# Second feed forward product ahead of the attention output product in the steady bodies of an audio tower

## The chip, the cores and the metric

The kernel runs on one core of one Trainium2 chip. The metric is device time in microseconds (us), from launch to end. PE is TensorE, DVE is VectorE, ACT is ScalarE, POOL is GpSimd, SP is SyncE.

## The reference

For 16 sequences of 375 steps with 256 features, all in float32:

- `h` = a linear layer over three time shifts (0, 3, 6) of the input; 369 steps remain.
- `h += Wo(gelu(gate) * scan)`: a layer norm of `h` feeds an input product of 768 columns (384 gate, 384 `u`); `u` goes through a causal convolution of 4 taps; a second product of `u` gives a forget gate and an input gate, which make the decay and the input of a linear recurrence `h = a*h + x` over time; the recurrence's output times the gelu of the gate goes through `Wo` (384 to 256). This last product is "the attention output product".
- `h += W2(gelu(W1(norm(h))))` with binarised weights (sign times a mean magnitude), 256 to 1024 to 256. The product with `W2` is "the second feed forward product".

## The kernel before

One sequence is one step of a software pipeline. In body `i` each engine works on sequence `i` (gates, recurrence, attention output), on sequence `i-1` (the feed forward part) and on sequence `i+1` (token layer, norm, input product, convolution). Time is cut in 3 tiles of 123 steps where time lies on partitions. Every float32 operand is split into a high and a low part, so a product is 3 matmuls (2 where the weight is a sign). Each engine has its own instruction stream in an order that is written out by hand; engines meet through counting semaphores. Bodies 0, 1, 14 and 15 are written out, bodies 2 to 13 are a loop of pairs. Bodies 1 to 14 run through the lines that the change touches.

PSUM has 8 banks and all are shared by several products, so the waits in the code are as much about banks as about data.

The order on PE in a body 2 to 14 (helpers in capitals): `C_forget(i)`, `C_input(i)` (27 matmuls of 370 columns each, the two gates), transposes of `xn2` of `i-1`, `A(i+1)` (token layer), `E(i-1, 0)` (first feed forward product), transposes of `xn1`, `E(i-1, 1)`, `B(i+1)` (input product, 36 matmuls), `D(i)` (attention output, 27 matmuls of 256 columns), `F(i-1)` (second feed forward product, 48 matmuls of 256 columns). All matmuls of these helpers but the transposes are recorded at line 971.

What the two products wait for:

- `D` writes banks 5, 6, 4. Its tiles wait for `y_lo` (the low part of the attention's state, DVE line 791), for the last feed forward gelus, and its third tile for the first gelu of the gate of `i+1` (bank 4).
- `F` writes banks 2 and 3. Its first wait is for all three gelus of the gate of `i+1`, which sit in banks 2, 3 and 4:

```python
                if exists(n + 2):
                    pe.wait_ge(gate_ready, 3 * (n + 2) + 3)
                for k, (a, b) in enumerate(parts(n)):
                    pe.wait_ge(g_lo, 2 * n + k + 1)
```

  Then part 0 (6 of 8 chunks of two tiles, 24 matmuls) waits for the first low part of the hidden layer, part 1 for the second (both DVE line 801).

ACT can start those gate gelus (line 463) only when all of `B` has ended (`gi_done`), and its order there is: one gelu, the three last taps of the convolution (line 455), the two other gelus, the high part of the hidden layer's second part (line 532).

On DVE the end of a body is: `y_low`, `ffn_low(i-1, 0)`, one convolution tap, `ffn_low(i-1, 1)`, two taps, `u_low(i+1)` (line 756, which releases the next `C_forget`), then `add_att(i, p)` (the residual adds, line 808, and the statistics of the norm), `norm` (line 715, gives `xn2`) and `scale_ffn(i-1)` (line 819, which empties banks 2 and 3). The next body's `C_input` waits for the residual adds (banks 5, 6, 4), and its transposes of `xn2` wait for `scale_ffn` (banks 2, 3) and for `norm`. Body 15 has an order of its own: there the transposes come after the first third of `C_input`. On POOL, `residual(i)` (line 307, the reciprocal root of the norm, and line 319) and `finish(i-1)` (line 378) use what `add_att` and `scale_ffn` give; SP stores the result.

Of the kernel before, what the change touches and what calls it, by code (L numbers as in the profile page):

```python
# [82 lines left out]
def need(eng, sem, value):  # L83

    if isinstance(value, int) and value <= 0:
        return
    eng.wait_ge(sem, value)
# [17 lines left out]
def at(i, k):  # L105

    return isinstance(i, int) and i == k


def tower(nc, xT, wtokT, wiT, wgT, woT, w1T, w2T, params, rows, out):  # L110
    with ExitStack() as ctx:
# [99 lines left out]
        def raw(a):  # L211

            return a.bitcast(F32)
# [17 lines left out]
        def exists(i):  # L231

            return not isinstance(i, int) or 0 <= i < NSEQ
# [389 lines left out]
        def _(dve):  # L623
# [129 lines left out]
            def u_low(n, chunks=range(KH)):  # L753
                for c in chunks:
                    dve.wait_ge(u_hi, 3 * n + c + 1)
                    dve.tensor_tensor(u_l[:, c, 0:T], uc[:, c], raw(u_h[:, c, 0:T]), ALU.subtract).then_inc(u_lo, 1)  # L756
# [46 lines left out]
            def add_att(n, p):  # L803

                banks = BANK_ATT_LAST if at(n, NSEQ - 1) else BANK_ATT
                for t in range(NT):
                    dve.wait_ge(att_done, 3 * n + t + 1)
                    dve.tensor_tensor(h[0:TT, p, t], h[0:TT, p, t], ps[0:TT, banks[t], 0:DIM],  # L808
                                      ALU.add).then_inc(h2_ready, 1)
                for t in range(NT):  # L810
                    dve.wait_ge(h2_ready, 3 * n + t + 1)
                    dve.bn_stats(stats[1][0:TT, t], h[0:TT, p, t]).then_inc(bn_ready[1], 1)  # L812
                moments(n, 1)

            def scale_ffn(n):
                dve.wait_ge(ffn_done, n + 1)
                need(dve, out_ready, n)
                for t in range(NT):
                    ins = dve.tensor_tensor(ffn_s[0:TT, t], ffn_tile(n, t), alpha2[0:TT, :], ALU.mult)  # L819
                ins.then_inc(ffn_scaled, 1)  # L820
# [87 lines left out]
            def body(i, p):  # L908
                if at(i, 0):
                    return first(i, p)  # L910
                if at(i, NSEQ - 1):
                    return last(i, p)
                input_term(i)
                if at(i, 1):
                    add_att(0, 0)
                    norm(0, 0, 1, xn2, xn2_ready, t2_done)
                    dve.wait_ge(xn2_ready, NT)
                    add_tok(2, 0, (0, 1))
                    xb_low(0)
                    add_tok(2, 0, (2,))  # L920
                else:
                    xb_low(i - 1)
                    add_tok(i + 1, 1 - p)
                moments(i + 1, 0)
                scale_input(i, 0, 2)
                norm(i + 1, 1 - p, 0, xn1, xn1_ready, t1_done)
                scale_input(i, 2, 3)
                recur(i, range(0, 1))
                xa_low(i + 1, BANK_T1)
                recur(i, range(1, KH))  # L930
                gated(i, p)
                y_low(i)
                ffn_low(i - 1, 0)
                conv(i + 1, (1,))
                ffn_low(i - 1, 1)
                conv(i + 1, (2, 3))
                u_low(i + 1)
                add_att(i, p)
                norm(i, p, 1, xn2, xn2_ready, t2_done)
                scale_ffn(i - 1)  # L940

            steps(dve, body)
            n = NSEQ - 1
# [23 lines left out]
        def _(pe):  # L967
# [68 lines left out]
            def B(n, prev):  # L1036

                for m in range(2 * KH):

                    held = {2: 5, 3: 3, 4: 4, 5: 2}  # L1040
                    if exists(prev) and m in held:
                        pe.wait_ge(g_ready, 8 * prev + held[m] + 1)
                    if at(n, 0) and m < KH:
                        pe.wait_ge(h_ready, NT + m + 1)
                    if at(n, 1) and m in (0, 1, 2, 5):

                        pe.wait_ge(tanh_ready, 6 if m == 5 else m + 3)
                    bank = BANK_U[m] if m < KH else BANK_GATE[m - KH]
                    f0 = HID + m * P if m < KH else (m - KH) * P
                    for k in range(KX):  # L1050
                        wh, wl = wi_h[:, k, f0:f0 + P], wi_l[:, k, f0:f0 + P]
                        if m == 0:
                            pe.wait_ge(xa_lo, 2 * n + k + 1)
                        ins = split_product(ps[:, bank, 0:TP], [(wh, xa_h[:, k]), (wl, xa_h[:, k]), (wh, xa_l[:, k])],
                                            k == 0, k == KX - 1)
                    ins.then_inc(gi_done, 1)
# [37 lines left out]
            def D(n, prev):  # L1094

                banks = BANK_ATT_LAST if at(n, NSEQ - 1) else BANK_ATT
                for t in range(NT):
                    if at(n, 0):
                        pe.wait_ge(tanh_ready, 6 + (1, 2, 6)[t])
                    elif at(n, NSEQ - 1):  # L1100
                        pe.wait_ge(g_ready, 8 * prev + t + 1)
                        if t == 0:
                            busy(banks[0], KEEP_WARM)
                    elif t < 2:
                        pe.wait_ge(g_ready, 8 * prev + 7 + t)
                    else:
                        pe.wait_ge(gate_ready, 3 * (n + 1) + 1)
                    for k in range(KH):
                        if t == 0 and (k == 0 or at(n, NSEQ - 1)):
                            pe.wait_ge(y_lo, n + 1 + k)  # L1110
                        yh, yl = (y[:, k, t * TT:(t + 1) * TT] for y in (y_h, y_l))
                        ins = split_product(ps[0:TT, banks[t], 0:DIM],
                                            [(yh, wo_h[:, k]), (yh, wo_l[:, k]), (yl, wo_h[:, k])],
                                            k == 0, k == KH - 1)
                    ins.then_inc(att_done, 1)
# [83 lines left out]
            def body(i, p):  # L1199
                if at(i, 0):  # L1200
                    C_forget(0)
                    pe.wait_ge(gate_ready, 3)
                    transposes(1, xn1, xn1_ready, BANK_T1_SECOND, t1_done)
                    C_input(0)
                    B(1, -1)
                    return
                if at(i, NSEQ - 1):

                    C_forget(i)
                    C_input(i, [KH])  # L1210
                    pe.wait_ge(ffn_scaled, i - 1)
                    transposes(i - 1, xn2, xn2_ready, BANK_T2, t2_done)
                    C_input(i, [KH + 1, KH + 2])
                    for part in range(len(parts(i - 1))):
                        E(i - 1, part)
                    D(i, i - 1)
                    F_last(i - 1, range(0, 3))

                    transposes(i, xn2, xn2_ready, BANK_T2_LAST, t2_done)
                    F_last(i - 1, range(3, 4))  # L1220
                    return
                C_forget(i)
                C_input(i)
                if at(i, 1):

                    pe.wait_ge(consts_ready, 3)
                    pe.wait_ge(folded, 4)
                    pe.wait_ge(gate_ready, 6)
                    for c in range(KF):
                        ins = pe.matmul(ps[:, BANK_ALPHA[0], 2 * c:2 * c + 2], stage_a[:, c * P:(c + 1) * P],  # L1230
                                        ones[:, 0:2], start=True, stop=True)
                    ins.then_inc(alpha_sum, 1)
                    pe.matmul(ps[:, BANK_ALPHA[1], 0:DIM], ones[:, :], stage_b[:, 0:DIM], start=True,
                              stop=True).then_inc(alpha_sum, 1)
                    pe.wait_ge(w_lo, 3)
                    D(0, -1)
                    A(2)
                    pe.wait_ge(alpha_ready, 2)
                    transposes(0, xn2, xn2_ready, BANK_T2, t2_done)
                else:  # L1240
                    pe.wait_ge(ffn_scaled, i - 1)
                    transposes(i - 1, xn2, xn2_ready, BANK_T2, t2_done)
                    A(i + 1)
                E(i - 1, 0)
                transposes(i + 1, xn1, xn1_ready, BANK_T1, t1_done)
                E(i - 1, 1)
                B(i + 1, i - 1)
                D(i, i - 1)
                F(i - 1)

            steps(pe, body)
            n = NSEQ - 1
# [40 lines left out]
```

## Time and profile before

| | us |
|---|---|
| three runs | 666.43, 667.52, 667.87 |
| median | 667.52 |
| span of the profiled execution (first to last instruction) | 664.0 |
| PE busy | 627.4 |
| DVE busy | 510.0 |
| ACT busy | 430.4 |
| POOL busy | 176.7 |

The profiled execution's own time is its span of 664.0 us; the runs hold some 3.5 us around the span besides. Busy time of PE counts overlapping matmuls once.

### The profile page before, as it was taken

The page shows a single profiled execution, that of the slowest core. Times are in us where ns is not written, and L with a number is a line of the kernel's source. Part 1 is how long each engine was busy: PE and PEld are TensorE (multiplying, and loading weights), DVE is VectorE, ACT ScalarE, POOL GpSimd, SP SyncE. Part 2 cuts the span into 40 slices and gives each one's busy share as a digit, 9 for nine tenths or more (in the row PEclk, how much of TensorE's full clock was granted, in tenths as well). Part 3 has the DMA queues.
Part 4 walks back from the last instruction along what each step waited for, and adds up shares of the span by engine and source line. Part 5 has one row for each costly group of instructions (what it writes and reads, how often), then busy time and mean ns, then how long its engine had stood idle before and what let it go on. Part 6 is the DMA issues. An engine that isn't in the chain of part 4 may idle for free.

```text
span 664.0 us, 11728 instructions
## 1 busy us (share of the span) xinstructions
PE 627.4 (94%) x4272; PEld 614.5 (93%) x4272; DVE 510.0 (77%) x987; ACT 430.4 (65%) x636; POOL 176.7 (27%) x140
## 2 busy tenths in 40 slices
PE   7767899999999999999999999999999999999785
PEld 7757799999999999999999999999999999999785
DVE  5898778687696858777786868768786868778774
ACT  5144777684848577584858668484867758485733
POOL 4498031214031131204022121303113120401231
PEclk8887899999999999999999999999999999999989
DMA  7300000100101010100101010000101010000001
GB/s 292 135 0 1 0 1 1 41 8 11 37 1 46 0 46 0 32 14 0 46 0 46 0 42 4 25 21 0 46 0 46 0 34 12 1 22 1 24 0 47
DMA packets 9579, 17.99 MB, mean 27 GB/s; under 512 B 582, under 2 KB 6486, under 8 KB 9174
## 3 DMA queue, kind: packets, MB, share of 16 engines
q1 hardware_dynamic: 9270, 17.43, 8.0%
q10 hardware_dynamic: 288, 0.28, 0.2%
q8 instruction: 13, 0.21, 0.1%
q14 instruction: 8, 0.07, 0.0%
HBM read 11.67 MB, written 6.05 MB: 27 GB/s over the span
## 4 chain that ended last, share of the span: by engine, by line
issue 40%; DVE 27%; PE 11%; POOL 9%; ACT 3%; DVEq 0%; POOLq 0%; ACTq 0%
PE ps L971 11%; POOL rstd L307 5%; DVE xn L715 5%; DVE uc L736 5%; DVE g_l L801 3%; ACT g_h L532 2%; DVE state L781 2%; POOL x_l L302 2%; DVE ffn_s L819 2%; POOL outb L378 2%; DVE u_l L756 2%; DVE state L787 1%; DVE stats L812 1%; DVE h L808 1%; DVE xa_l L721 1%
## 5 line engine op out<-in xcount | busy, mean ns | idle before, releaser
L971 PE MATMUL ps<-u_h,wg_h 128*128 128x370 f32 x288 | 98.4, 342 | 7.6 <-DVE u_l L756 7.6
L971 PE MATMUL ps<-u_h,wg_l 128*128 128x370 f32 x288 | 98.5, 342 | 0.0
L971 PE MATMUL ps<-u_l,wg_h 128*128 128x370 f32 x288 | 97.3, 338 | 0.0
L307 POOL TENSOR_TENSOR rstd<-var_eps,mhalf 123x3 f32<-123x3 f32 x32 | 36.8, 1148 | 227.4 <-DVE var_eps L707 227.4
L971 PE MATMUL ps<-w_sign,g_h 128*123 128x256 f32 x384 | 92.2, 282 | 0.0
L971 PE MATMUL ps<-w_sign,g_l 128*123 128x256 f32 x384 | 91.7, 281 | 0.0
L971 PE MATMUL ps<-xb_h,w_sign 128*128 128x370 f32 x256 | 86.5, 338 | 1.1 <-DVE xb_l L767 1.1
L715 DVE TENSOR_SCALAR xn<-h,mean,rstd 123x256 f32<-123x256 f32 x96 | 66.4, 747 | 26.8 <-POOL rstd L307 26.8
L971 PE MATMUL ps<-xb_l,w_sign 128*128 128x370 f32 x256 | 84.9, 332 | 0.0
L302 POOL TENSOR_TENSOR x_l<-x_raw,x_h 128x750 fp32r<-128x750 f32 x15 | 31.0, 2069 | 200.9 <-ACT x_h L430 200.9
L971 PE MATMUL ps<-tok_wh,x_h 128*123 128x256 f32 x270 | 76.0, 287 | 2.5 <-ACT tok_wh L417 2.5
L736 DVE SCALAR_TENSOR_TENSOR uc<-ps,par,uc 128x368 f32<-128x368 f32 (+2 forms) x144 | 77.0, 594 | 1.2 <-ACT uc L455 0.8
L525 ACT ACTIVATE g<-ps,par,alpha 128x369 f32<-128x369 f32 x128 | 74.4, 669 | 1.6 <-PE ps L971 1.4
L971 PE MATMUL ps<-tok_wl,x_h 128*123 128x256 f32 x270 | 75.0, 284 | 0.0
L971 PE MATMUL ps<-tok_wh,x_l 128*123 128x256 f32 x270 | 74.5, 281 | 0.0
L971 PEld LDWEIGHTS ps<-w_sign,g_l 128*123 128x123 f32 x384 | 70.7, 184 | 0.0
L971 PEld LDWEIGHTS ps<-w_sign,g_h 128*123 128x123 f32 x384 | 70.5, 184 | 0.0
L971 PE MATMUL ps<-xa_h,wi_h 128*128 128x370 f32 x192 | 65.3, 340 | 1.0 <-ACT state L481 0.2
L481 ACT ACTIVATE decay<-ps,half_bg 128x369 f32<-128x369 f32 x48 | 27.2, 571 | 57.3 <-PE ps L971 57.3
L971 PEld LDWEIGHTS ps<-u_h,wg_h 128*128 128x128 f32 x288 | 55.8, 194 | 8.7 <-DVE u_l L756 7.6
L971 PE MATMUL ps<-xa_h,wi_l 128*128 128x370 f32 x192 | 63.8, 332 | 0.0
L971 PE MATMUL ps<-xa_l,wi_h 128*128 128x370 f32 x192 | 63.6, 331 | 0.0
(130 smaller groups left out, 1618.9 us busy)
## 6 DMA issues: line engine op xcount, KB each, us to landing
x_raw<-xT SPq DMA_DIRECT2D x16, 375.0 KB, 8.7
out<-outb SPq DMA_DIRECT2D x15, 369.0 KB
g<-wgT SPq DMA_DIRECT2D x1, 1152.0 KB, 10.7
stage_a<-w1T SPq DMA_DIRECT2D x1, 1024.0 KB, 6.1
stage_b<-w2T SPq DMA_DIRECT2D x1, 1024.0 KB, 4.7
stage_a<-wtokT SPq DMA_DIRECT2D x2, 384.0 KB, 6.4
stage_b<-wiT SPq DMA_DIRECT2D x1, 768.0 KB, 8.5
g<-woT SPq DMA_DIRECT2D x1, 384.0 KB, 2.9
```

What stands on the lines that cost most here:

```text
L302: pool.tensor_tensor(lo, x_raw[:, p], raw(hi), ALU.subtract).then_inc(x_split, 1)
L307: pool.tensor_tensor(rstd[which][0:TT, :], var_eps[which][0:TT, :], mhalf[0:TT, :], ALU.pow).then_inc(rstd_ready[which], 1)
L378: pool.tensor_tensor(outb[0:TT, p], outb[0:TT, p], ffn_s[0:TT], ALU.add).then_inc(out_ready, 1)
L481: act.activation(dst, ps[:, fg_banks(n)[m], 0:T], ACT.Tanh, scale=0.5, bias=half_bg[:, m:m + 1]).then_inc(tanh_ready, 1)
L525: act.activation(g[:, c], ps[:, e_banks(n)[c], 0:T], ACT.Gelu, scale=alpha1[:, c:c + 1], bias=par[:, S_B1 + c:S_B1 + c + 1]).then_inc(g_re ...
L532: act.activation(g_h[:, a:b], g[:, a:b], ACT.Copy).then_inc(g_hi, 1)
L715: dve.tensor_scalar(xn[0:TT, t], h[0:TT, p, t], mean[which][0:TT, t:t + 1], rstd[which][0:TT, t:t + 1], ALU.subtract, ALU.mult).then_inc(r ...
L736: dve.scalar_tensor_tensor(out=uc[:, c, d:T], in0=ps[:, BANK_U[c], 0:T - d], scalar=par[:, w:w + 1], in1=uc[:, c, d:T], op0=ALU.mult, op1= ...
L756: dve.tensor_tensor(u_l[:, c, 0:T], uc[:, c], raw(u_h[:, c, 0:T]), ALU.subtract).then_inc(u_lo, 1)
L781: dve.tensor_tensor_scan(state[:, c], decay[:, c], state[:, c], 0.0, ALU.mult, ALU.add).then_inc(scanned, 1)
L801: dve.tensor_tensor(g_l[:, a:b], g[:, a:b], raw(g_h[:, a:b]), ALU.subtract).then_inc(g_lo, 1)
L971: ins = pe.matmul(acc, a, b, start=(first and k == 0), stop=(last and k == len(pairs) - 1))
```

## The change

In bodies 1 to 14, PE issues `F(i-1)` ahead of `D(i)`, and DVE runs `scale_ffn(i-1)` ahead of `add_att(i)` and `norm(i)`. No instruction is added or removed, and no wait inside the helpers is changed.

```diff
@@ DVE body
                 u_low(i + 1)
+                scale_ffn(i - 1)
                 add_att(i, p)
                 norm(i, p, 1, xn2, xn2_ready, t2_done)
-                scale_ffn(i - 1)
@@ PE body
                 E(i - 1, 1)
                 B(i + 1, i - 1)
+                F(i - 1)
                 D(i, i - 1)
-                F(i - 1)
```

## Rows read from the trace of the kernel before

**Rows 1.** The page: busy time by engine.

```profile
PE 627.4 (94%) x4272; PEld 614.5 (93%) x4272; DVE 510.0 (77%) x987; ACT 430.4 (65%) x636; POOL 176.7 (27%) x140
```

**Rows 2.** Windows, one steady body: length, busy by engine, PE clock, DMA.

```profile
280.00:318.00 38.00, 37.94 (x267) 37.40 (x266) 29.21 (x60) 26.55 (x40) 8.60 (x7) 1.00 0.08 22
```

**Rows 3.** Timeline of PE around one `D` and `F`: start, duration, operation.

```profile
295.79 0.33 PE L971 MATMUL ps<-xa_l,wi_h 128*128 128x370 f32 x1
295.96 0.28 PE L971 MATMUL ps<-wo_h,y_h 128*123 128x256 f32 x1
...
299.15 0.31 PE L971 MATMUL ps<-w_sign,g_h 128*123 128x256 f32 x1
...
304.88 0.33 PE L971 MATMUL ps<-u_h,wg_h 128*128 128x370 f32 x1
```

**Rows 4.** Timeline of ACT, the same stretch.

```profile
296.16 0.48 ACT L463 ACTIVATE gate<-ps 128x369 f32<-128x369 f32 x1
296.53 1.75 ACT L455 ACTIVATE uc<-ps,par 128x369 f32<-128x369 f32 x3
298.16 0.86 ACT L463 ACTIVATE gate<-ps 128x369 f32<-128x369 f32 x2
298.88 0.85 ACT L532 ACTIVATE g_h<-g 128x738 fp32r<-128x738 f32 x1
```

**Rows 5.** Timeline of DVE, the same stretch; in brackets idle before and its releaser.

```profile
296.26 2.47 DVE L801 TENSOR_TENSOR g_l<-g,g_h 128x2214 fp32r<-128x2214 f32 x1 [0.63 <-ACT g_h L532]
...
300.17 0.92 DVE L801 TENSOR_TENSOR g_l<-g,g_h 128x738 fp32r<-128x738 f32 x1
...
304.05 1.45 DVE L756 TENSOR_TENSOR u_l<-uc,u_h 128x369 fp32r<-128x369 f32 x3
305.40 1.08 DVE L808 TENSOR_TENSOR h<-h,ps 123x256 f32<-123x256 f32 x3
...
309.26 2.31 DVE L715 TENSOR_SCALAR xn<-h,mean,rstd 123x256 f32<-123x256 f32 x3 [0.97 <-POOL rstd L307]
311.50 1.07 DVE L819 TENSOR_TENSOR ffn_s<-ps,alpha 123x256 f32<-123x256 f32 x3
```

**Rows 6.** Timeline of PE, its next transposes of `xn2`.

```profile
314.12 0.79 PE L1031 MATMUL ps<-ident,xn 123*128 123x123 f32 x6
```

**Rows 7.** Timeline of PE after an idle stretch early on.

```profile
69.50 0.43 PE L971 MATMUL ps<-u_h,wg_h 128*128 128x370 f32 x1 [3.32 <-DVE u_l L756]
69.77 0.33 PE L971 MATMUL ps<-u_h,wg_l 128*128 128x370 f32 x1
...
71.18 0.51 PE L971 MATMUL ps<-u_h,wg_l 128*128 128x370 f32 x1
71.49 0.51 PE L971 MATMUL ps<-u_l,wg_h 128*128 128x370 f32 x1
```

**Rows 8.** Timeline of PE, three more idle stretches.

```profile
52.91 0.67 PE L1031 MATMUL ps<-ident,xn 123*128 123x123 f32 x2 [4.15 <-DVE xn L715]
...
615.22 0.85 PE L1031 MATMUL ps<-ident,xn 123*128 123x123 f32 x6 [1.44 <-DVE ffn_s L819]
...
630.75 0.57 PE L971 MATMUL ps<-wo_h,y_h 128*123 128x256 f32 x1 [3.24 <-DVE y_l L886]
```

**Rows 9.** Windows of PE: length, busy, granted clock, DMA.

```profile
49.84:56.66 6.82, 3.75 (x13) 0.50 0.01 2
...
70.32:73.73 3.41, 3.41 (x12) 0.50 0.00 0
...
613.00:617.00 4.00, 2.56 (x18) 1.00 0.00 0
...
630.11:636.93 6.82, 5.16 (x21) 0.50 0.00 0
```

**Rows 10.** Timelines of POOL and ACT in body 15.

```profile
625.43 1.87 POOL L357 TENSOR_TENSOR g_l<-g,g_h 128x738 fp32r<-128x738 f32 x1 [8.12 <-ACT g_h L532]
...
628.15 0.64 ACT L525 ACTIVATE g<-ps,par,alpha 128x369 f32<-128x369 f32 x1
```

## The prediction

> **What bounds the kernel now.** I read the page first: PE is busy for 627.4 of 664.0 us, no other engine above 77% [rows 1]. Then windows over one steady body: PE has work for 37.94 of 38.00 us, at a granted clock of 1.00 (2.4 GHz), while DVE and ACT have 29 and 27 [rows 2]. Then PE's timeline at the end of a body: the last matmul of `B` is issued at 295.79, `D` starts at 295.96, `F` at 299.15, the next body's `C_forget` at 304.88, each right behind the last [rows 3]. So in the steady bodies PE's issue is the bound, and any time for which it issues nothing lengthens the body by as much, unless a later wait of PE shrinks; in these bodies it has none to shrink.
>
> Then ACT and DVE in the same stretch, to see when `F` is allowed to start. `F` needs three gate gelus. The first starts at 296.16, when `B` has just ended (295.79 + 0.33 = 296.12); then come three last taps from 296.53 and the other two gelus from 298.16 to 298.16 + 0.86 = 299.02 [rows 4]. `F` also needs the low part of six chunks, which DVE writes from 296.26 to 298.73 [rows 5]. Both are done by 299.02; `F` starts at 299.15. The 3.19 us of `D` (299.15 - 295.96) cover this wait almost exactly. The same holds in all 14 bodies that the change touches (1 to 14): the distance from `D`'s start to `F`'s is 3.19 or 3.20 in each.
>
> **The change part by part.** Nothing is added or removed, so all of it is order.
>
> *PE: `F` ahead of `D`.* After `B`, PE stands at `F`'s first wait. What releases it doesn't depend on `D`: the gelu chain starts when `B` ends and ACT is free, and the low part waits on ACT's copy. So the release stays at 299.02 on this clock, and with 0.06 for the signal `F` starts at 299.08; that is an estimate between 0 and 0.13, the distance at which `F` followed the gelus before (299.15). PE loses 299.08 - 295.96 = 3.12 us of issue per body. Queued behind the wait are the 48 matmuls of `F`, then the 27 of `D`, which were ready, then the next `C_forget`. `F`'s second part waits for DVE's second low part, at 300.17 + 0.92 = 301.09 [rows 5]; 24 matmuls at 0.119 apart bring PE there at about 301.9, so it does not stall twice (margin 0.8 us).
>
> Starting again after an idle stretch costs a little: at 69.50 the second matmul came 0.27 us after the first [rows 7], where 0.17 is the rule (295.79 to 295.96) [rows 3]: 0.10 more.
>
> *The clock.* The idle time, seen as the profile counts it, is 299.08 - 296.12 = 3.0 us. The trace of before holds six idle stretches of PE of 1.8 to 4.2 us, and each is followed, or overlapped at its end, by a stretch at 0.50 (1.2 GHz); three of them are shown: 3.32 us before 69.50, 4.15 before 52.91, 3.24 before 630.75 [rows 7, 8], with the low stretches 70.32 to 73.73, 49.84 to 56.66 and 630.11 to 636.93 [rows 9]. After a gap of 1.44 us the clock stayed at 1.00 [rows 8, 9]. A gap of 3.0 is among those that cost. The price: in the low stretch matmuls of 370 columns come 0.31 apart (71.18, 71.49) [rows 7] against 0.17, so 0.445 of the time is lost: 1.5 us of 3.41. In four of the six cases the fall came 0.5 to 0.9 us after the gap, and the whole 1.5 is paid; at 630.11 it came 0.64 before the gap's end, so (3.41 - 0.64) x 0.445 = 1.23; at 49.84 it came 3.07 before, 0.15. The two long low stretches held a further wait or a longer gap; I count one of 3.41 each. Mean: (4 x 1.52 + 1.23 + 0.15) / 6 = 1.24 us per body, an estimate. Bounds: 0 (no fall) and 1.5, or 1.5 twice if the low state lasts as in the two long ones.
>
> The Trainium skill, page "TensorE: Matmul & The Clock Gate", section "HAM oscillation — how this bites in real kernels", describes this: idle gaps between bursts of matmuls put the engine back to half rate, at a loss of half of the throttled time. By that rule the stretch of 3.41 us would cost 1.7 rather than 1.5, and the sum would rise by some 2.6 us over 14 bodies. The trace agrees on the fall and shows a slightly smaller loss (0.31 against 0.17 us apart).
>
> *DVE: `scale_ffn` ahead of `add_att`.* Three instructions, 1.07 us [rows 5]. They wait for `F`'s end, which now comes some 3.2 us before `D`'s. DVE is through with `u_low` at 305.50 [rows 5]; in the new order `F` ends at about 299.08 + 0.1 + 5.73 + 1.24 = 306.2 and `D` 3.2 later, at 309.4. So `scale_ffn` is done by 307.3, while `D` still runs, and costs nothing: its cover is `D`'s time. Behind it stand `add_att`, the norm and the next body's DVE work. `add_att` now trails `D`'s third tile: end at about 309.9. From there the norm took 311.57 - 306.48 = 5.1 us to its last tile [rows 5], so `xn2` is complete at 315.0, its first tile 1.5 earlier. PE reaches the transposes of `xn2` one `C_forget` and one `C_input` after `D`, 9.24 us (304.88 to 314.12) [rows 3, 6], at 318.5: a margin of 3.5 us. The residual adds must be done before `C_input`, 4.6 us after `D`: margin 4. Without these margins each microsecond missing would be a microsecond per body.
>
> *What else is moved.* `u_l` for `C_forget`, until now done just in time (first chunk about 304.55 against 304.88) [rows 3, 5], gets some 3 to 4 us of slack; that buys nothing, as PE didn't wait. POOL's `finish` and SP's store get their `ffn_s` no later relative to the body; no DMA is issued earlier or later in PE's order.
>
> *Body 15.* There the transposes come after 36 matmuls rather than 54, and PE waited 1.44 us at 615.22 for `scale_ffn(13)`, which stood behind the norm [rows 8]. With `scale_ffn` early this wait goes. What is late next is the ACT and DVE chain of the last attention output (PE's wait of 3.24 at 630.75), which starts partly from these transposes. I take 1.1 of 1.44 back, once; bounds 0 and 1.44.
>
> **Sum.** Per body 3.12 + 0.10 + 1.24 = 4.46; 14 bodies give 62.4; less 1.1: 61.3 us. On the span: 664.0 + 61.3 = 725.3. The runs lie 3.5 above the span (667.5 against 664.0), so 728.8 us.
>
> **The rivals.**
>
> *The clock stays up.* The idle time costs 3.22 per body and no more: 14 x 3.22 - 1.1 = 44.0, 711.5 us. For it: the gap is the shortest but two of those that were followed by a fall. Against: even 1.78 us was followed by one. 10%.
>
> *The low state lasts longer*, two stretches per gap as at 630.11, or a second wait inside `F` or at the transposes: up to 1.5 more per body, 750 us. For it: two of six cases. Against: in both PE had a longer gap or a second wait inside the low stretch, and `F`, `D` and `C` are 75 matmuls and more without one. 7%.
>
> *Not slower: `D` passes the waiting `F`.* If PE issued `D`'s ready matmuls while `F` waits, the order would be that of before, and only body 15 would change: 667.5 - 1.1 = 666.4. It decides wholly: either PE overtakes or not. Against it: before 630.75 PE sat idle at `D(15)`, though the first tile of `F(14)` behind it had its inputs (POOL's low part at 627.30, the last gelu it waits for at 628.79) [rows 10]; nothing was issued until `y_l` came. 1%.
>
> The Trainium skill, "TensorE: Matmul & The Clock Gate", section "Step-by-step: what each phase is for", has matmuls stay in program order, only weight loads being drawn ahead. That idle stretch agrees.
>
> *Not slower: PE has hidden slack.* If matmuls were spaced by something else than PE, 3 us could be made up within a body. It needs 4.5 us of slack in every body. Against: the spacing follows the granted clock (0.17 at 1.00, 0.31 at 0.50). 2%: up to 667.5.
>
> **Numbers.** The forecast has 80%, with its clock term falling in most bodies. A change within 0.2% (1.3 us) is about what a measurement of this kernel can't tell from none; slower has 97%, the same 2%, faster 1%. Low end 716: the clock falls in one body of four (0.32 per body). High end 738: 1.9 per body. This leaves out the two outer rivals and the overtaking, some 2 in 10.
>
> **What the profile after would show.** An idle stretch of 3.0 us before the first `F` matmul in bodies 1 to 14, released by ACT at line 463 (not by DVE at 801); the granted clock of a steady body at about 0.96 in place of 1.00; a low stretch of 3.4 us on or behind most of these gaps; bodies longer by some 4.5 us; no wait for `u_l` or `xn2` in the loop; the 1.44 us before the transposes of body 15 gone. I would be wrong if the gap is much under 3 us (the gelus earlier than on this clock), if the clock holds, or if PE's row shows a second wait inside `F`.

## The result: 7.0% slower, 15 us less than forecast

The changed kernel took 713.78 us (median of 4 runs, 711.86 to 717.14), the kernel before 666.97 (665.49 to 667.87) in the same comparison: ratio 1.0703, 95% interval 1.0674 to 1.0732. The forecast of 728.8 us had the direction and the place; 713.8 lies below its range of 716 to 738.

PE's waits in the changed kernel, longest in total first (waiting line, who ended the wait: total, times, longest):

```profile
PE ps L971 <- ACT gate L463: 41.3, 14, 3.0
PE ps L1031 <- DVE xn L715: 8.7, 6, 4.2
PE ps L971 <- DVE u_l L756: 6.9, 3, 3.5
PE ps L971 <- DVE y_l L886: 4.9, 3, 3.2
```

The first line is new: one wait in each of the 14 bodies, all ended by the gate gelus on ACT. The others are at the ends of the kernel and were there before; the wait for `scale_ffn` in body 15 [rows 8] is gone.

One steady body on PE, from the end of `B` to the next transposes of `xn2`, which answers to [rows 3, 6]:

```profile
314.41 0.33 PE L971 MATMUL ps<-xa_l,wi_h 128*128 128x370 f32 x1
317.69 0.38 PE L971 MATMUL ps<-w_sign,g_h 128*123 128x256 f32 x1 [2.95 <-ACT gate L463]
317.90 0.28 PE L971 MATMUL ps<-w_sign,g_l 128*123 128x256 f32 x1
...
323.46 0.28 PE L971 MATMUL ps<-wo_h,y_h 128*123 128x256 f32 x1
...
326.66 0.33 PE L971 MATMUL ps<-u_h,wg_h 128*128 128x370 f32 x1
...
335.88 0.79 PE L1031 MATMUL ps<-ident,xn 123*128 123x123 f32 x6
```

ACT in the same body, answering to [rows 4]:

```profile
314.77 0.48 ACT L463 ACTIVATE gate<-ps 128x369 f32<-128x369 f32 x1
315.14 1.75 ACT L455 ACTIVATE uc<-ps,par 128x369 f32<-128x369 f32 x3
316.77 0.86 ACT L463 ACTIVATE gate<-ps 128x369 f32<-128x369 f32 x2
```

The gelus end at 316.77 + 0.86 = 317.63 and `F` starts 0.06 later. The next matmul behind `B` could have been issued at 314.58, so 3.11 us of issue are lost. At the restart the second matmul comes 0.09 later than the rule (0.21 behind the first, where 0.12 is the rule), but `F` as a whole is only 0.04 longer than before (5.77 from its first matmul to the next product's, before 304.88 - 299.15 = 5.73). Then `D` runs, and neither `D` nor the `C` behind it waits for anything.

DVE, answering to [rows 5]:

```profile
322.68 1.44 DVE L756 TENSOR_TENSOR u_l<-uc,u_h 128x369 fp32r<-128x369 f32 x3
324.04 1.08 DVE L819 TENSOR_TENSOR ffn_s<-ps,alpha 123x256 f32<-123x256 f32 x3
325.03 0.41 DVE L808 TENSOR_TENSOR h<-h,ps 123x256 f32<-123x256 f32 x1
325.80 0.42 DVE L808 TENSOR_TENSOR h<-h,ps 123x256 f32<-123x256 f32 x1 [0.35 <-PE ps L971]
326.86 0.42 DVE L808 TENSOR_TENSOR h<-h,ps 123x256 f32<-123x256 f32 x1 [0.64 <-PE ps L971]
...
330.06 2.31 DVE L715 TENSOR_SCALAR xn<-h,mean,rstd 123x256 f32<-123x256 f32 x3 [0.97 <-POOL rstd L307]
```

`scale_ffn` starts straight behind `u_low`; the residual adds now trail `D` tile by tile. `xn2` is complete at 332.37, 3.5 us ahead of the transposes at 335.88: the margin of the forecast.

What went otherwise is the granted clock of TensorE: 1.00 is its level of 2.4 GHz, 0.50 that of 1.2 GHz. A fall to the lower level is called "a fall" below. The same view as [rows 2, 9] (length, PE busy, granted clock, DMA): six microseconds from `F`'s start in bodies 1, 6, 12, 13 and 14 of the changed kernel, then a long stretch:

```profile
112.73:118.73 6.00, 6.00 (x50) 1.00 0.00 0
317.69:323.69 6.00, 6.00 (x50) 1.00 0.00 0
563.61:569.61 6.00, 6.00 (x50) 1.00 0.00 0
604.62:610.62 6.00, 6.00 (x37) 0.72 0.00 0
647.15:653.15 6.00, 6.00 (x38) 0.72 0.02 4
...
150.00:600.00 450.00, 416.96 (x2890) 1.00 0.06 19
```

All 14 gaps are 2.95 us long to 0.01, but only the last two were followed by a fall. In these two, `F` took 7.30 us from its first matmul to `D`'s, against 5.77 in the others (317.69 to 323.46): 1.53 us for a fall, the size forecast. Behind the other twelve the clock did not fall.

```profile
604.62 0.38 PE L971 MATMUL ps<-w_sign,g_h 128*123 128x256 f32 x1 [2.95 <-ACT gate L463]
...
611.92 0.28 PE L971 MATMUL ps<-wo_h,y_h 128*123 128x256 f32 x1
```

The span's 49.4 us (713.4 against 664.0): 2.8 lie before the changed bodies (`B(2)` started at 103.40 in place of 100.57, more of the start ran at 0.50 in this execution), 14 x 3.15 = 44.1 are the gaps (bodies without a fall lasted 41.00, from `F` at 276.69 to 317.69, against 37.84 before), 2 x 1.53 = 3.1 the falls, and 0.8 came back after body 14 (from the start of `C_forget(15)` to the end 55.77 us, before 56.53). The 0.2 left over is rounding and small differences.

### The profile page after: what moved, and what is told of

The parts are those of the page before. It is cut to its first block, busy times and chain, and to the rows that moved or that the text cites. A ratio compares the mean times of both kernels' runs of the same rounds, so it can differ in the third digit from the quotient of the medians.

```text
span 713.4 us, 11728 instructions
## 1 busy us (share of the span) xinstructions
PE 637.2 (89%) x4272; PEld 620.6 (87%) x4272; DVE 511.2 (72%) x987; ACT 429.7 (60%) x636; POOL 176.9 (25%) x140
## 4 chain that ended last, share of the span: by engine, by line
issue 48%; DVE 14%; PE 14%; POOL 14%; ACT 7%; DMA 1%; ACTq 0%; POOLq 0%; SPq 0%; DVEq 0%
PE ps L971 14%; POOL outb L319 4%; DVE xn L715 4%; POOL x_l L302 4%; POOL rstd L307 3%; POOL outb L378 3%; ACT g_h L532 3%; DVE state L781 2%; ACT uc L455 2%; DVE state L787 1%; DVE uc L736 1%; DMA stage_a<-wtokT 1%; ACT gate L463 1%; DVE xa_l L721 1%; DVE sp L654 1%
## 5 line engine op out<-in xcount | busy, mean ns | idle before, releaser
L971 PE MATMUL ps<-w_sign,g_h 128*123 128x256 f32 x384 | 96.5, 291 | 41.3 <-ACT gate L463 41.3
L971 PEld LDWEIGHTS ps<-w_sign,g_h 128*123 128x123 f32 x384 | 73.2, 191 | 45.6 <-ACT gate L463 45.6
L971 PE MATMUL ps<-w_sign,g_l 128*123 128x256 f32 x384 | 94.7, 287 | 0.0
L971 PEld LDWEIGHTS ps<-w_sign,g_l 128*123 128x123 f32 x384 | 73.4, 191 | 0.0
```

The source lines that it names most:

```text
L971: ins = pe.matmul(acc, a, b, start=(first and k == 0), stop=(last and k == len(pairs) - 1))
```

## The experiments

Eight kernels, each timed beside the kernel before: 667.24 us beside experiments 1, 2, 4 and the first kernel of 3, which ran on one chip, and 667.07 beside the other four, which ran on a second. Two questions: is the wait at `F`'s head the whole loss, and why did the clock hold?

**1. PE's part alone.** DVE keeps the old order.

```diff
-                D(i, i - 1)
                 F(i - 1)
+                D(i, i - 1)
```

> F ahead of D on PE alone, DVE in its old order. Theory (the idle time at F's first wait is the whole loss): 14 x 3.15 = 44 us over before, as in the changed kernel, and no gain in body 15, since scale_ffn stands behind the norm again: 710 to 718 us, 14 waits of 2.95 us for the gate gelus. Rival (part of the loss comes from DVE's new order): under 705 us.

Measured 717.69 us (714.24 to 720.54), ratio 1.0747 (1.0719 to 1.0776): inside the expected range, and 14 waits for the gelus:

```profile
PE ps L971 <- ACT gate L463: 41.4, 14, 3.0
```

So the loss comes with PE's order alone; DVE's new order is no part of it. The 4 us above the changed kernel are no more than falls can make: 6 of 14 gaps had one in this profiled execution (9 us) against 2 (3 us). The expectation missed in one detail: body 15 gained here too. From `C_forget(15)` to `D(15)` it took 22.59 us (before 23.28), as PE's wait for `scale_ffn` shrank from 1.44 to 0.5 us.

**2. DVE's part alone.** PE keeps the old order.

```diff
                 u_low(i + 1)
+                scale_ffn(i - 1)
                 add_att(i, p)
                 norm(i, p, 1, xn2, xn2_ready, t2_done)
-                scale_ffn(i - 1)
```

> scale_ffn ahead of the residual adds on DVE alone, PE in its old order. Theory: nothing in the loop, since F has ended when DVE is through with u_low and xn2 has 2.5 us of slack; body 15 loses its wait of 1.44 us: 0.5 to 1.4 us faster than before, ratio 0.998 to 0.999, and no wait of PE in the loop. Rival (the 1.07 us of scale_ffn put before the adds delay xn2 and PE waits for it): up to 14 us slower.

Measured 666.46 us, ratio 0.9991, interval 0.9978 to 1.0003: no difference that can be told. The loop has no wait, as expected, but body 15 gives nothing back either. PE's wait there only changed its releaser (PE, transposes and `D` of body 15):

```profile
615.53 0.40 PE L1031 MATMUL ps<-ident,xn 123*128 123x123 f32 x2
616.17 0.43 PE L1031 MATMUL ps<-ident,xn 123*128 123x123 f32 x2 [0.24 <-DVE xn L715]
616.91 0.43 PE L1031 MATMUL ps<-ident,xn 123*128 123x123 f32 x2 [0.31 <-DVE xn L715]
632.43 0.57 PE L971 MATMUL ps<-wo_h,y_h 128*123 128x256 f32 x1 [3.23 <-DVE y_l L886]
```

With `scale_ffn` first, `xn2` stands behind its 1.07 us, so DVE is through with the same work at about the same time. From the start of `C_forget(15)` to `D(15)` it takes 632.43 - 609.18 = 23.25 us, before 630.75 - 607.47 = 23.28. In the changed kernel it is 679.34 - 657.63 = 21.71; there `scale_ffn` runs while `D` is still under way, as the body shown above has it.

**3. The gap filled.** The changed kernel, with spare matmuls on ones ahead of `F` (their bank is overwritten by `D`; the added wait keeps them off it until it is free, and PE didn't stop there).

```diff
                 B(i + 1, i - 1)
+                pe.wait_ge(g_ready, 8 * (i - 1) + 7)
+                busy(BANK_ATT[0], 20)
                 F(i - 1)
```

> The changed kernel with 20 spare matmuls of 128 columns on ones (about 2.4 us, result overwritten) between B and F, so that PE works through most of the wait. Theory: the wait for the gelus is the loss whatever PE does in it, and the spare matmuls only keep the clock up: no stretch at 0.50 in the loop, 710 to 712 us, waits of about 0.6 us left. Rival (the falls of the clock are most of the loss): well under 705 us.

Measured 727.95 us, ratio 1.0913 (1.0889 to 1.0936): a miss, by my sizing. Each spare matmul is recorded as two of 0.11 us, so 20 of them took 4.4 us, longer than the wait they were to fill, and PE waited for nothing. (The trace of before shows this size: its 12 spare matmuls ahead of `D(15)` are 24 records, 2.84 us from 624.67.) 14 x 4.4 = 62 over before, less the 0.8 at the end, is the 727.95. The clock stayed at 1.00 throughout the loop. Again with 12:

> As the filled gap before, but with 12 spare matmuls instead of 20: each of the 20 was recorded as two of 0.11 us, 4.4 us in all, longer than the wait. 12 should take 2.6 us of the 3.1. Theory: PE works through most of the wait, the rest of it stays as idle time of some 0.3 to 0.5 us, no stretch at 0.50 in the loop, and the time is that of the changed kernel without its falls: 708 to 712 us. Rival (spare work ahead of F costs by itself): 14 x 2.6 us more, about 748 us.

Measured 710.27 us (709.08 to 711.02), ratio 1.0649 (1.0618 to 1.0679). PE around one gap:

```profile
272.32 2.84 PE L977 MATMUL ps<-ones 128*128 128x128 f32 x24
275.43 0.38 PE L971 MATMUL ps<-w_sign,g_h 128*123 128x256 f32 x1 [0.27 <-ACT gate L463]
```

The idle time is down to 0.27 us, the clock stays at 1.00 from 150 to 650 us, and the loss is still there: 710.27 - 667.07 = 43.2 = 14 x 3.15 - 0.9. So the wait costs whether PE idles in it or not. The 3.5 us between this kernel and the changed one would be 2 or 3 falls of 1.5 there in the median run; that is an estimate, as only one run of each kernel was profiled.

**4. Bodies longer by a little.** Spare matmuls between `F` and `D`: the gap keeps its length, the gaps come further apart.

```diff
                 F(i - 1)
+                pe.wait_ge(g_ready, 8 * (i - 1) + 7)
+                busy(BANK_ATT[0], 2)
                 D(i, i - 1)
```

> The changed kernel with 2 spare matmuls of 128 columns (0.24 us) between F and D, so that every body is 0.24 us longer; the gap ahead of F stays 2.95 us. Theory (whether the clock falls after a gap depends on where the gap lies in time, and bodies of 40.99 us keep putting it in nearly the same harmless place): most of the 14 gaps are now followed by a fall, 3.3 us for the matmuls and 14 to 20 us for the clock: 727 to 735 us. Rival (a gap of 2.95 us is as a rule too short for a fall, and the two falls seen were chance): 3.3 us more than the changed kernel, 714 to 718 us, with 0 to 4 falls.

Measured 742.37 us (740.73 to 744.05), ratio 1.1143 (1.112 to 1.1166): above the range of the theory and 24 us above anything that the rival allows. The gaps are 2.95 us as before, but in all 14 bodies the clock fell, up to 0.9 us ahead of the gap's end or up to 1.4 behind it (six microseconds from `F`'s start in bodies 1, 2, 6 and 14):

```profile
109.94:115.94 6.00, 6.00 (x37) 0.72 0.00 0
152.92:158.92 6.00, 6.00 (x28) 0.50 0.00 1
326.92:332.92 6.00, 6.00 (x40) 0.77 0.00 0
673.41:679.41 6.00, 6.00 (x38) 0.72 0.02 4
```

Five of the 14, as that at 152.92, lasted about twice as long; `F` took 8.4 to 8.5 us there. The spare matmuls take 0.37 us per body (117.25 to 117.62), so without falls this kernel would need 710.3 + 14 x 0.37 = 715.5; the falls cost the other 27 us, 1.9 per body (a long one some 2.7, by `F`'s time).

**5. Bodies longer by 3.3 us.** The same with 15 spare matmuls.

> The changed kernel with 15 spare matmuls (3.3 us by the durations of the run with 20) between F and D instead of 2. Theory (where the gap lies in time decides on the fall): at this length of the body the gaps keep their place from body to body nearly as in the changed kernel, so 0 to 4 of 14 are followed by a fall: 710 + 14 x 3.27 + 0 to 5 = 754 to 761 us, only some 12 to 19 us above the run with 2 spare matmuls although 26 more matmul records of 0.11 us in each body take 40 us. Rival (spare matmuls or a longer body bring on the falls): all 14 fall again, 742 + 40 = 782 us or more.

Measured 758.82 us (758.42 to 759.18), ratio 1.138 (1.1351 to 1.141), as the theory has it. With 40 us more of spare work than in the run before, only 16 us more time. In the profiled execution one gap was followed by a fall, that of body 1 (six microseconds from `F`'s start in bodies 1, 2 and 6):

```profile
111.68:117.68 6.00, 6.00 (x39) 0.75 0.00 0
157.35:163.35 6.00, 6.00 (x50) 1.00 0.01 4
334.73:340.73 6.00, 6.00 (x51) 1.00 0.00 0
```

So neither the spare matmuls nor a longer body brings the falls on by itself, and the gap's length does not decide alone. What fits, and what gave the expected 754 to 761 us ahead of this run, is that it matters where in time the gap lies. (Experiments 4 and 5 ran on different chips. Both chips show gaps of nearly the same length that pass and gaps that don't: 8 and 6 of 14 in experiment 1, 10 and 4 in experiment 7. The two lengths were not tried on one chip.) After the fall of body 1 the next gap came 45.67 us later, all others 44.34 apart; the fall itself moved the next gap to a place where it passed.

**6. Two of `D`'s three tiles ahead of `F`.**

```diff
                 B(i + 1, i - 1)
+                D(i, i - 1, (0, 1))
                 F(i - 1)
-                D(i, i - 1)
+                D(i, i - 1, (2,))
```

> The changed kernel, but with the first two of D's three tiles ahead of F and the third behind it. Theory (F's release does not move, the work ahead of it covers the wait): 18 matmuls of 0.118 us cover 2.13 of 3.12 us, about 1.0 us per body is lost, no fall of the clock: 678 to 684 us, PE's waits for the gelus 0.8 to 0.9 us. Rival (any wait at F's head draws a fall, or the order F ahead of the last tile costs by itself): 690 us or more.

Measured 681.57 us, ratio 1.0218 (1.019 to 1.0246). PE's wait for the gelus:

```profile
PE ps L971 <- ACT gate L463: 11.4, 14, 0.8
```

No fall in the loop. Two of `D`'s three tiles give back about two thirds of the loss, 14.5 us being left of 43 without falls: what `D` hid was time, tile by tile. (In the diff, `D`'s third argument names its tiles; the line that adds it is left out.)

**7. All gate gelus ahead of the last taps on ACT**, in the changed kernel.

```diff
-                gate_gelu(i + 1, 1 - p, GATE_ORDER[:1])
-                last_tap(i + 1)
-                gate_gelu(i + 1, 1 - p, GATE_ORDER[1:])
+                gate_gelu(i + 1, 1 - p)
+                last_tap(i + 1)
```

> The changed kernel with all three gate gelus ahead of the last taps on ACT. Theory: the gelus end about 1.5 us earlier and F is then released by DVE's first low part, 0.29 us earlier than now: waits of 2.65 us released by DVE line 801, 4 us less over 14 bodies, 705 to 713 us with the falls that this length of body happens to draw. Rival (the gelus are not the last release, or the taps that now come later hold up u_l and C_forget): no gain, or a new wait of PE for u_l in the loop, 714 us or more.

Measured 715.0 us (713.75 to 717.89), ratio 1.073 (1.0689 to 1.0771): the mechanism as expected, the time two microseconds above it.

```profile
PE ps L970 <- DVE g_l L800: 38.8, 14, 2.8
```

The releaser is now DVE's first low part (one line higher in this file), the waits 2.75 to 2.77 us rather than 2.65. That is 14 x 0.18 = 2.5 us less; no wait for `u_l` appeared in the loop. The clock gave it back: in the profiled execution four gaps were followed by falls, two of them through the whole six microseconds (315.34 and 523.49 below; `F` took 8.45 and 8.49 us there, 2.7 more), and the four runs show a mean clock of 0.959 to 0.967, the changed kernel 0.966 to 0.975.

```profile
274.56:280.56 6.00, 6.00 (x51) 1.00 0.00 0
315.34:321.34 6.00, 6.00 (x28) 0.50 0.00 0
523.49:529.49 6.00, 6.00 (x28) 0.50 0.00 0
```

None of the eight is faster than the kernel before by more than its runs scatter.

## Why the prediction missed

*`F` is released by the gelus, which do not move, and `D` hid that wait:* right, and shown three ways: the releaser and the 2.95 us in the profile after, the two tiles ahead (experiment 6), and the earlier gelus, where the next releaser took over (experiment 7). Forecast 3.12 of issue and 0.10 for the restart; measured 3.11, and of the restart 0.04 to 0.05 stayed.

*PE is the bound, so the wait lengthens the body in full:* right. Bodies grew from 37.84 to 41.00 us, and nothing in the loop gave any of it back. `D` didn't pass the waiting `F`, though it was ready.

*DVE's order costs nothing in the loop:* right (experiment 2).

*Body 15 gives 1.1 us back:* 0.8 measured. The wait for `scale_ffn` goes only with both halves of the change: PE's order alone leaves 0.5 of it, DVE's alone turns it into a wait for `xn2`. With both, `D(15)` is reached 1.57 us sooner after `C_forget(15)`, but half of that is lost again behind it; `D(15)` itself took 0.6 us longer than before.

*The runs lie 3.5 us above the span:* this mixes two executions. In each run on record 1.8 us lie outside the span (715.2 against 713.4); the rest is that the profiled execution of before was shorter than its median run. The forecast difference of 61.3 us is not touched by it.

*The clock, 1.24 us per body:* wrong, and this is the term that put the time out of its range. The size of a fall was right (1.53, and some 2.7 for the long ones of experiments 4 and 7), but 2 of 14 gaps drew one in the profiled run: 0.22 per body, below even the 0.32 of the range's low end. With 0.22 the sum is 14 x (3.15 + 0.22) - 0.8 = 46.4 us, and 46.8 were measured between the medians. That closeness is partly luck: the profiled run was 1.4 us slower than the median one, and 2.8 us of it lie at its start, for which the sum has no term.

The step that failed is the reading of six idle stretches at the start and end of the kernel before, all followed by a fall in one execution, as a price that each of the 14 gaps in the loop pays. The stretches themselves do not always draw a fall. The wait ahead of `C_forget(1)` is one of the six [rows 7], and the code up to it is the same in all ten kernels; of the ten profiled executions, three (experiments 5 and 6 and the second kernel of 3) show no fall there. The first line is before, the other two are experiment 6 (window: length, PE busy, granted clock, DMA):

```profile
69.50:75.50 6.00, 6.00 (x26) 0.72 0.00 0
...
71.60 0.44 PE L971 MATMUL ps<-u_h,wg_h 128*128 128x370 f32 x1 [3.28 <-DVE u_l L756]
...
71.60:77.60 6.00, 5.57 (x31) 1.00 0.00 0
```

Nor are the 14 gaps of the loop independent of each other. They are one gap repeated at an even distance. At about 41 us apart a gap that passes is mostly followed by one that passes: the first 12 of the changed kernel did. A fall makes its body longer and so moves the next gap. In the changed kernel and in experiments 1 and 7 the falls came in pairs of neighbouring bodies (13 and 14; 1 and 2, 5 and 6, 13 and 14; 6 and 7, 11 and 12). At 0.37 us more per body all 14 fell and the time was 742, above the high end of my range; at 3.3 us more nearly all passed again. The rival that the clock stays up (711.5) was nearer, for a reason that it did not name; without falls, experiment 3 measured 710.3.

The Trainium skill, "TensorE: Matmul & The Clock Gate", section "What's actually happening", says that the chip's watch over PE's activity runs freely and does not start anew with the kernel, so the moment at which the clock changes differs from run to run. The traces agree as far as the wait ahead of `C_forget(1)` goes: the same code, with a wait of 3.1 to 3.3 us, kept its clock in three executions and lost it in seven. The four runs of the changed kernel differ too (711.86 to 717.14 us, mean clocks 0.966 to 0.975), but their times do not follow the mean clock: the slowest had 0.970. What exactly a place in time must have for a gap to pass stays open here.

## What to carry to other kernels

Before two independent products are swapped, look for which of them waits on a release that the other's time was covering: here `D`'s 3.19 us covered `F`'s 3.12 within a tenth of a microsecond, and on a full engine the wait is paid in each body. Forecast the clock's part of a periodic idle gap as anything from none to all of the gaps (here 1, 2, 4, 6 and 14 of 14), not as a mean over unrelated gaps, and hold both ends in the range. And an edit of a third of a microsecond in such a loop can move the time by 4%, most of it through the clock, so compare variants by their gaps and waits as well as by their times.

## What was not expected of the hardware

The same idle stretch of 2.95 us on PE was followed by a stretch at 1.2 GHz in 2 of 14 and 6 of 14 bodies (the changed kernel and PE's part alone, where a body without a fall lasts 41.0 us), in 14 of 14 with 0.37 us added to each body, and in 1 of 14 with 3.3 us added. A float32 matmul of 128 columns on ones is recorded as two of 0.11 us.
